# Shared expert in two halves, another order of weight buffers and early row gathers in a routed feed-forward kernel

### What is the reference?

```python
def ffn(h):                                  # h: 2048 tokens x 1024
    scores = sigmoid(h @ router_w.T)         # 32 experts in 4 groups
    idx = top4(scores within the best 2 groups)
    w = 2.5 * scores[idx] / sum(scores[idx])
    mixed = sum(w[k] * down[idx[k]] @ (silu(gate[idx[k]] @ h) * (up[idx[k]] @ h)) for k in range(4))
    shared = (silu(h @ sg.T) * (h @ su.T)) @ sd.T      # inner width 1024, an expert's is 512
    return mixed + shared

x = x + 0.5 * ffn(layernorm(x))
x = x + attention(layernorm(x))              # one head of 128, causal
x = x + 0.5 * ffn(layernorm(x))
```

### What does the change do?

The shared stage goes half by half: all four token blocks with the half `a` = 0 of the inner width (16 steps), then all four with `a` = 1. A down block now covers one token block and one half (4 matmuls to a sum where it was 8), so `x_sb` is added to in 64 pieces, not 32, and a tile of `x_sb` is final only in the second half. `hfm` holds 4 chunks, not 8; two of the row gather buffers have memory of their own (`xg3`), and five row gathers are issued ahead of the weights, not three. The six weight buffers are given to the lanes in another order, with other waits; the shared weights are loaded half by half. Eight of the 32 copies go into the last slots of the first sparse stage.

```diff
@@ -97,15 +97,16 @@
     xln = sb("xln", [128, 2 * 1024], BF16)
     wT_sb = [sb(f"wT{b}", [128, 12288], BF16) for b in range(3)]
     x_b = x_sb[:, :].bitcast(BF16)
-    wL = [x_b[:, 0:12288], wT_sb[1][:, 0:12288], x_b[:, 12288:24576],
-          wT_sb[0][:, 0:12288], wT_sb[2][:, 0:12288], xfm[:, 0:12288]]
+    wL = [wT_sb[1][:, 0:12288], wT_sb[0][:, 0:12288], x_b[:, 0:12288],
+          x_b[:, 12288:24576], wT_sb[2][:, 0:12288], xfm[:, 0:12288]]
     mgb = [wT_sb[b][:, 0:8192].bitcast(F32) for b in (0, 2)]
     xg2 = sb("xg2", [128, 1024], BF16)
     xgT = sb("xgT", [128, 2 * 1024], BF16)
     sG = sb("sG", [128, IC * NTW], BF16)
-    hfm = sb("hfm", [128, 2 * IC * NTW], BF16)
-    xg = [xln[:, 0:1024], xln[:, 1024:2048], xg2[:, :]] + [
-        hfm[:, 1024 * i:1024 * (i + 1)] for i in (1, 2, 3)]
+    hfm = sb("hfm", [128, IC * NTW], BF16)
+    xg3 = sb("xg3", [128, 2048], BF16)
+    xg = [xln[:, 0:1024], xln[:, 1024:2048], xg2[:, :], xg3[:, 0:1024],
+          xg3[:, 1024:2048], hfm[:, 1024:2048]]
     hb = [sG[:, 1024:1536], sG[:, 1536:2048]]
     hT = [hfm[:, 0:512], hfm[:, 512:1024]]
     qfm = wT_sb[1][:, 0 * T:1 * T]
@@ -258,11 +259,11 @@
         i_.then_inc(S["rt_r"], 1)
 
     def pe_shared_gu(te, inv, q):
-        nt, a, c = q // 8, q // 4 % 2, q % 4
+        a, nt, c = q // 16, q // 4 % 4, q % 4
         i = 32 * inv + q
         wT = wT_sb[2 * a]
         gps, ups = pGU[2 * (q % 2)], pGU[2 * (q % 2) + 1]
-        if q in (0, 4):
+        if q in (0, 16):
             te.wait_ge(S[f"w_gu{a}"], 16 * (inv + 1))
         if i >= 2:
             te.wait_ge(S["sh_act"], i - 1)
@@ -285,36 +286,36 @@
                 start=(kk == 0), stop=(kk == KC - 1))
         i_.then_inc(S["sh_u"], 1)
 
-    def pe_shared_down(te, inv, nt):
-        te.wait_ge(S["sh_mul"], 32 * inv + 8 * (nt + 1))
-        if nt == 0:
-            te.wait_ge(S["w_dn0"], 16 * (inv + 1))
-            te.wait_ge(S["w_dn1"], 16 * (inv + 1))
+    def pe_shared_down(te, inv, blk_):
+        a = blk_ // 4
+        te.wait_ge(S["sh_mul"], 32 * inv + 4 * (blk_ + 1))
+        if blk_ % 4 == 0:
+            te.wait_ge(S[f"w_dn{a}"], 16 * (inv + 1))
         for gi in range(2 * NSUB):
             s_, h2 = gi // 2, gi % 2
-            D = 32 * inv + 8 * nt + gi
+            D = 64 * inv + 8 * blk_ + gi
             if D >= 2:
                 te.wait_ge(S["sh_acc"], D - 1)
-            for ac in range(2 * IC):
-                o = 8192 + 1024 * (ac % 4) + 512 * h2
+            for c in range(IC):
+                o = 8192 + 1024 * c + 512 * h2
                 i_ = te.matmul(
                     pD[gi % 2][:, 0:512],
-                    hfm[:, NTW * ac + 128 * s_:NTW * ac + 128 * (s_ + 1)],
-                    wT_sb[2 * (ac // 4)][:, o:o + 512], start=(ac == 0), stop=(ac == 7))
+                    hfm[:, NTW * c + 128 * s_:NTW * c + 128 * (s_ + 1)],
+                    wT_sb[2 * a][:, o:o + 512], start=(c == 0), stop=(c == IC - 1))
             i_.then_inc(S["sh_d"], 1)
 
     def pe_shared(te, inv):
         for q in range(32):
             pe_shared_gu(te, inv, q)
-            if q in (8, 16, 24):
-                pe_shared_down(te, inv, q // 8 - 1)
+            if q >= 4 and q % 4 == 0:
+                pe_shared_down(te, inv, q // 4 - 1)
             if 12 <= q < 20:
                 for t in range(2 * q - 24, 2 * q - 22):
                     pe_rows(te, inv, t)
             if q == 8:
                 pe_rank(te, inv)
-        pe_shared_down(te, inv, 3)
-        te.wait_ge(S["sh_acc"], 32 * (inv + 1))
+        pe_shared_down(te, inv, 7)
+        te.wait_ge(S["sh_acc"], 64 * (inv + 1))
         te.wait_ge(S["rt_row"], inv + 1)
 
     def pe_sp_xtr(te, inv, k):
@@ -817,11 +818,14 @@
         elif q == 20:
             dve_slots(v, dv, inv)
 
-    def dve_shared_acc(v, inv, nt):
+    def dve_shared_acc(v, inv, blk_):
         for gi in range(2 * NSUB):
-            t, h2 = NSUB * nt + gi // 2, gi % 2
+            D = 64 * inv + 8 * blk_ + gi
+            t, h2 = NSUB * (blk_ % 4) + gi // 2, gi % 2
             xsub = x_sb[:, 1024 * t + 512 * h2:1024 * t + 512 * (h2 + 1)]
-            v.wait_ge(S["sh_d"], 32 * inv + 8 * nt + gi + 1)
+            v.wait_ge(S["sh_d"], D + 1)
+            if blk_ >= 4:
+                v.wait_ge(S["sh_acc"], D - 31)
             v.scalar_tensor_tensor(out=xsub, in0=pD[gi % 2][:, 0:512], scalar=0.5,
                                    in1=xsub, op0=ALU.mult,
                                    op1=ALU.add).then_inc(S["sh_acc"], 1)
@@ -831,15 +835,15 @@
             dve_bias(v)
         for q in range(32):
             i = 32 * inv + q
-            if q in (8, 16, 24):
-                dve_shared_acc(v, inv, q // 8 - 1)
+            if q >= 4 and q % 4 == 0:
+                dve_shared_acc(v, inv, q // 4 - 1)
             dve_route_step(v, dv, inv, q)
             v.wait_ge(S["sh_u"], i + 1)
             v.wait_ge(S["sh_act"], i + 1)
-            v.tensor_mul(out=hfm[:, NTW * (q % 8):NTW * (q % 8 + 1)],
+            v.tensor_mul(out=hfm[:, NTW * (q % 4):NTW * (q % 4 + 1)],
                          in0=pGU[2 * (q % 2) + 1][:, 0:NTW],
                          in1=sG[:, NTW * (q % 4):NTW * (q % 4 + 1)]).then_inc(S["sh_mul"], 1)
-        dve_shared_acc(v, inv, 3)
+        dve_shared_acc(v, inv, 7)
 
     def dve_sp_xt(v, inv, k):
         J = NSCHED * inv + k
...
@@ -1115,17 +1120,18 @@
         g.wait_ge(S["rt_row"], inv + 1)
         for p in range(3):
             g.wait_ge(S[f"ln_st{p}"], 16 * LNS[p] * (inv + 1))
-        for k in range(3):
+        for k in range(5):
             pool_sp_x(g, inv, k, bound)
         for k in range(NL):
-            if k == 0:
+            if k == 1:
+                g.wait_ge(S["sh_d"], 64 * inv + 32)
+            elif k == 2:
                 g.wait_ge(S["xs_a"], 96 * (inv + 1))
-            elif k == 2:
+            elif k == 3:
                 g.wait_ge(S["xs_b"], 96 * (inv + 1))
-            elif k == 3:
-                g.wait_ge(S["sh_d"], 32 * (inv + 1))
-                for x in range(3, XB):
-                    pool_sp_x(g, inv, x, bound)
+            elif k == 4:
+                g.wait_ge(S["sh_d"], 64 * (inv + 1))
+                pool_sp_x(g, inv, 5, bound)
             pool_sp_w(g, inv, k, bound, 0)
             if inv == 1 and k == 0:
                 g.wait_ge(S["w_cv"], 16 * NR)
@@ -1143,6 +1149,8 @@
                     g.wait_ge(S["sp_d"], 2 * J)
                     pool_sp_w(g, inv, m - 1 + NL, bound, 1)
                 pool_sp_out(g, inv, m - 1, bound)
+            if inv == 0 and m in TAIL:
+                pool_convert(g, TAIL[m], TAIL[m] + 1)
         pool_sp_out(g, inv, NSCHED - 1, bound)
         if inv == 0:
             for w_in, w_sb_ in ((wq_in, wqb), (wk_in, wkb), (wv_in, wvb)):
@@ -1153,19 +1161,18 @@
             g.wait_ge(S["mg_acc"], 4 * TT)
             for a in range(2):
                 pool_shared_w(g, a, 0, 8192, "gu")
-            for a in range(2):
                 pool_shared_w(g, a, 8192, 12288, "dn")
-            pool_convert(g, 8, 16)
+            pool_convert(g, 16, 24)
             g.wait_ge(S["ln_x"], 3 * TT - 2)
-            pool_convert(g, 16, NR)
+            pool_convert(g, 24, NR)
 
     def pool_program(g):
         pool_setup(g)
         g.wait_ge(S["ln_x"], TT - 4)
         pool_shared_w(g, 0, 0, 8192, "gu")
         g.wait_ge(S["ln_x"], TT)
+        pool_shared_w(g, 0, 8192, 12288, "dn")
         pool_shared_w(g, 1, 0, 8192, "gu")
-        pool_shared_w(g, 0, 8192, 12288, "dn")
         pool_shared_w(g, 1, 8192, 12288, "dn")
         pool_convert(g, 0, 8)
         bound = {"out": g.to_reg(4 * T - 1), "tok": g.to_reg(T - 1),
@@ -1185,7 +1192,7 @@
 
     def sp_spill(sy, inv):
         for t in range(TT):
-            sy.wait_ge(S["sh_acc"], 32 * inv + 2 * (t + 1))
+            sy.wait_ge(S["sh_acc"], 64 * inv + 32 + 2 * (t + 1))
             done = "xs_a" if t < 6 else "xs_b" if t < 12 else "xs_c"
             sy.dma_start(out=xs_d[128 * t:128 * (t + 1), :],
                          in_=x_sb[:, 1024 * t:1024 * (t + 1)]).then_inc(S[done], 16)
@@ -1226,6 +1233,7 @@
         sy.wait_ge(S["y_st"], 16 * TT)
 
     POOL_IDENT = 2
+    TAIL = {80 + 2 * i: 8 + i for i in range(8)}
     POOL_XG2 = 3
     POOL_CONSTS = 19
     LNS = (6, 5, 5)
```

More of the change, by code:

```diff
@@ L1047, in pool_setup @@
         n(g.memset(xg2[:, :], 0.0))
+        g.memset(xg3[:, :], 0.0)
         n(g.memset(maskq[:, :], 0.0))
```

### Where does the old version spend its time?

One profiled execution on the slowest core, in us unless ns is written; L12 is line 12 of the kernel. 1 busy time (PEld: TensorE's weight loads), 2 busy tenths in 40 slices (PEclk: granted clock), 3 DMA queues, 4 the chain that ended last, 5 costly groups with the idle time before them and its releaser, 6 DMA issues.

```text
span 2511.5 us, 30297 instructions; the slowest of 8 cores (2460.5 to 2511.5 us)
## 1 busy us (share of the span) xinstructions
PE 1730.5 (69%) x9563; PEld 843.0 (34%) x9739; DVE 893.5 (36%) x1599; ACT 518.6 (21%) x846; POOL 801.6 (32%) x836
## 2 busy tenths in 40 slices
PE   2979758587887858822474879869597788789200
PEld 1434324243443324411222434334243344344100
DVE  4564212121222212248657665212122222222355
ACT  5101112121222212212335201112122222222000
POOL 0001325354554534410000101336264465465000
PEclk9989979788999979965685899989798899899655
DMA  8976989999999998069794999999999899981598
GB/s 231 142 132 113 193 187 190 191 202 198 194 189 215 206 182 199 27 211 307 220 153 82 161 124 159 220 214 211 220 221 218 221 200 188 228 214 31 197 316 298
DMA packets 139754, 477.29 MB, mean 190 GB/s; under 512 B 63557, under 2 KB 63685, under 8 KB 121170
## 3 DMA queue, kind: packets, MB, share of 16 engines
q0 software_dynamic: 104400, 349.49, 71.9%
q1 hardware_dynamic: 33026, 117.45, 13.7%
q10 hardware_dynamic: 2176, 8.39, 1.1%
HBM read 1344.41 MB, written 167.77 MB: 602 GB/s over the span
## 4 chain that ended last, share of the span: by engine, by line
PE 36%; DMA 29%; DVE 12%; another core or an unknown queue 11%; issue 7%; ACT 2%; POOL 1%; DVEq 0%; ACTq 0%; SPq 0%; POOLq 0%
DMA x_sb<-wch,idxwi 13%; PE pa L364 8%; DMA x_sb<-xs_d 8%; PE pa L375 7%; PE pb L348 6%; DMA wT<-wch,idxwi 5%; PE pb L300 4%; DVE x_sb L884 4%; PE pa L282 2%; PE pa L270 2%; DMA xfm<-wch,idxwi 2%; PE pb L325 2%; DMA xln_d<-xln 1%; PE pb L334 1%
## 5 line engine op out<-in xcount | busy, mean ns | idle before, releaser
L857 DVE COPY hfm<-pb 128x512 bf16<-128x512 bf16 x192 | 81.6, 425 | 827.9 <-PE pb L334 579.8
L364 PE MATMUL pa<-wT,xgT 128*128 128x512 bf16 x766 | 208.2, 420 | 130.9 <-DMA wT<-wch,idxwi 119.6
L993 ACT COPY x_sb<-pb 128x512 f32<-128x512 f32 x256 | 146.5, 587 | 485.7 <-PE pb L348 369.4
L1003 ACT ACTIVATE sG<-pa 128x512 bf16<-128x512 f32 x192 | 115.1, 600 | 511.2 <-PE pa L364 420.9
L348 PE MATMUL pb<-wT,hfm 128*128 128x512 bf16 x768 | 188.3, 389 | 33.8 <-DVE hfm L857 23.6
L884 DVE SCALAR_TENSOR_TENSOR x_sb<-wT,w4a,x_sb 128x1024 f32<-128x1024 f32 x128 | 164.4, 1284 | 124.2 <-DMA x_sb<-xs_d 113.4
L1086 POOL DMA_INDIRECT xln<-xln_d,rowi x64 | 66.0, 1031 | 444.6 <-issue 154.4
L872 DVE TENSOR_TENSOR sG<-pa,sG 128x512 bf16<-128x512 f32 x192 | 132.2, 689 | 211.8 <-remote 102.5
L849 DVE COPY xgT<-pb 128x1024 bf16<-128x1024 bf16 x192 | 132.6, 690 | 166.5 <-remote 72.9
L375 PE MATMUL pa<-wT,xgT 128*128 128x512 bf16 x768 | 185.2, 385 | 0.0
L364 PE MATMUL pa<-x_sb,xgT 128*128 128x512 bf16 x512 | 134.4, 410 | 63.3 <-DMA x_sb<-wch,idxwi 50.3
(11 more groups left out here) (207 smaller groups left out, 2367.9 us busy)
## 6 DMA issues: line engine op xcount, KB each, us to landing
wT<-pout_d SPq DMA_DIRECT2D x32, 2048.0 KB, 10.4
wcache<-wch POOLq DMA_DIRECT2D x32, 1024.0 KB, 64.7
xs_d<-x_sb SPq DMA_DIRECT2D x32, 512.0 KB, 30.5
x_sb<-xs_d SPq DMA_DIRECT2D x32, 512.0 KB, 12.0
x_sb<-x ACTq DMA_DIRECT2D x8, 1024.0 KB, 17.2
wT<-wsh POOLq DMA_DIRECT2D x4, 2048.0 KB, 16.7
y<-x_sb SPq DMA_DIRECT2D x16, 512.0 KB, 14.0
xln_d<-xln SPq DMA_DIRECT2D x22, 256.0 KB, 3.0
```

The costliest lines, as they stand in the source:

```text
L364: i_ = te.matmul(pGU[k % 2][:, 0:512], xT[:, 128 * kk:128 * (kk + 1)], wL[b][:, 512 * kk:512 * (kk + 1)], start=(kk == 0), stop=(kk == KC ...
L993: s.copy(out=mixsc[q][:, 512 * h2:512 * (h2 + 1)], in_=pD[h2][:, 0:512]).then_inc(S["sp_ev"], 1)
```

### How long did it take before?

| what | value |
|---|---|
| median of 3 runs (lowest to highest) | 2514.45 us (2495.37 to 2528.22) |
| the profiled execution's own time | 2513.07 us |
| its span, slowest core (all cores) | 2511.5 us (2460.5 to 2511.5) |
| TensorE matmul busy | 1730.5 us, 69% |
| VectorE / ScalarE / GpSimd busy | 893.5 / 518.6 / 801.6 us |
| software DMA queue (gathers, copies, stores by rows) | 349.49 MB, 71.9% of 16 engines |
| hardware DMA queue of SyncE and ScalarE | 117.45 MB, 13.7% |
| chain that ended last | TensorE 36%, DMA 29%, VectorE 12% |

### What happened to the run time?

Change in run time: +2.1%.

The changed kernel takes 2565.01 us (median, lowest 2561.04) where the kernel before takes 2513.98 us: a ratio of 1.021, 95% interval 1.0164 to 1.0257. It is slower, by 51 us; whether by more than 2% this interval leaves open. Run once more on another chip it was 1.0325 times the kernel before (1.0261 to 1.0389). In some executions the cores of one die run at a lower clock and take longer; those are left out of every ratio and mean here.

What follows compares the result with a forecast made beforehand. The prediction took the kernel, where the change acts, to be bound by the weight gathers on the DMA engines. It summed 2514 + 20 (two stages after absorption) - 6 (copies moved) = 2528 us, range 2480 to 2560.

Steps and rivals of the forecast that it cites:

- The index comes 7 us later: At the index step, q = 20, five down blocks stand ahead, not two; the gathers start 7 us later.
- The added sums cost 1 us a stage, VectorE barely keeps up: Shared stages: 32 extra adds cost VectorE 22 us a stage, a sum takes 0.87 us; 1 us a stage lost.
- Spills move 11 us of DMA work into the full stretch: Half of the 16 spills ran in idle time before the indices; now 11 us fall into 225 to 250 us.
- The third weight comes 10 us earlier: Issued behind the spills, it waits for six tiles, not twelve: about 10 us earlier, worth perhaps 5 us.
- Part of 28 us is absorbed, net 20 us for the two stages: Net 14 us a stage, 28 us in two; where TensorE ends a stage part is absorbed, leaving 20 us.
- The copies fit and give 6 us: Eight copies fit where the DMA share is 0.05; layernorm and second shared stage lose them, giving 6 us.
- The way to be slower by over 2%, 2568 us: Nothing absorbed, 8 us a stage of TensorE waiting for VectorE, 10 us lost at the merge: 2568 us; chance 0.11.

### Why was the prediction wrong?

The forecast was 2528 us, within 2480 to 2560; measured were 2565 us. The direction was right. Two terms were far too small, the delay of the routing's indices and the cost of the eight copies, and the absorption that was counted on did not come.

**The main cause is that the DMA engines, which set the pace of the sparse stage, are left idle for longer ahead of it: the indices that the gathers need come 21 us late in both parts, not 7, and half of the spills no longer run in the idle time before them.** Slot 80, up to which the DMA engines are nearly full, is 23 us late in the first part and 17 in the second: 40 of the 59.5 us that the cores lose on average. In the first part the engines are busy for the same time (867.6 us, was 866.6) and idle for 69.1 us, was 47.3. That is 12 us more up to 135 us behind the stage's start, where spills used to run, 14.5 us more from 135 to 160, where gathers used to run, and 5 us less from there on.

Three experiments bear on it. With the index 32 us late in the kernel before, the kernel lost 36 us in the cores' mean on its chip, a little over half of the delay of the two parts (its shared stages also ended 5 to 7 us later). With the index put 12 us earlier in the changed kernel the loss was 49 us, not 58. With the shared stage made 20 us longer and the index left in its place, the kernel lost 12 us. The changed kernel has both, 21 us for the index and 15 to 19 for the end of the stage. Scaled to these, the first and the third of them give some 24 and 9 to 11 us of the 40, an estimate that takes the loss to be proportional to the delay. The spills' share is read from the traces alone; no run separates it.

**The second cause are the eight copies, 26 us.** The forecast put them where the DMA share is 0.05 and gave them a gain of 6 us. That share was read from the last 50 us of one core, which is the emptiest of the eight: in slots 80 to 95 its engines were busy for 13 of 95 us, on another core for 57 of 97 us, on average for 36.7 of 95.0. The copies need some 80 us of the 16 engines, and the average room is 58. With the copies alone put into the kernel before, slot 80 to 95 took 109 us instead of 95 and the merge began 30 us behind slot 95 instead of 19, and in the second half nothing came back. With them put back in the changed kernel both stretches returned to 94 and 19 us. In the changed kernel the merge begins 12.8 us later behind slot 95. Some 8 us of that is the last stores, which GpSimd issues as it does the copies: the merge's loads, which wait for them, are asked for 13 us behind slot 95, not 5. By the Trainium skill, "DMA: Bandwidth & Descriptors", section Issuing engines are not separate DMA queues, DMAs of all issuing engines run on the same 16 DMA engines and interleave; the traces agree, as the merge's loads come from SyncE and the copies from GpSimd, and from those loads to the first add it is 17.6 us, was 13.1.

Point by point:

- *The index comes 7 us later.* It came 21 us later, in both parts. The forecast counted the half down block more that lies ahead of step 20, and not that VectorE's adds of a down block now stand ahead of the last routing piece in the same step: with that piece put ahead of them the index came 12 us earlier. TensorE's waits on VectorE in the first shared stage grew from 21 to 30 us (core 2), and a down block takes 8.2 us, not 6.9.
- *The added sums cost 1 us a stage, VectorE barely keeps up.* Wrong in size. With two banks a sum of four matmuls takes 1.02 us and not 0.87: 0.69 us of add, 0.87 of matmuls and the two hand-overs, divided by two. A third bank brought it to 0.87, shortened the stage by 5 us and gave the kernel nothing, so this term is not what decided.
- *Spills move 11 us of DMA work into the full stretch.* Right for the first part: from 60 to 135 us behind the stage's start the spills' queue took 10.2 us of the engines and takes nothing now. In the second part it comes to less, some 3 us of work more behind the index, as copies kept the engines busy ahead of it in the kernel before. That the spills now also hold up the fourth weight (asked for 36 us later behind the stage's start in the first part, 22 in the second) left no idle time: from 185 to 300 us in the first part the engines are full.
- *The third weight comes 10 us earlier.* It came 11 us later in the first part and 8 in the second, since the six tiles that it waits for are spilled only in the second half of the width.
- *Part of 28 us is absorbed, net 20 us for the two stages.* 40 us in the cores' mean; in the first part the idle time added up to 135 and from 135 to 160 us is 27 us, and 5 of them come back.
- *The copies fit and give 6 us.* They cost 26 us; from the first merge to the end the kernel before with the copies moved takes 1383 us, was 1382.
- *The way to be slower by over 2%, 2568 us.* The time is near the measured one; its terms are not, and that is luck: it had 10 us at the merge, where there are 13, nothing between slots 80 and 95, where there are 12 to 15, and 8 us a stage for short sums, which a third bank did not give back.

Open: how much of the delay is due to the spills alone; a kernel with the spills spread otherwise wasn't tried. The slots' other order of buffers and the two more row gathers ahead weren't tried alone; the latter put 2.6 us more of issue between the index and the first weight.

### What carries over to other kernels?

In a stage that the DMA engines bound, ask first when they can start on its work and what used to fill them until then: idle time added ahead of the stage was lost nearly in full here (22 of 27 us in the first part), while the load that was issued 36 us late cost nothing by itself, as others kept the engines full. A low DMA share on one core is no room for more transfers: add up the free time of the stretch on every core, and set it against the time that the transfers take. Halving the work of a sum halves the time in which its evacuation must come round; count hand-overs, not only the busy times of the two engines.

### What did the runs show of the hardware?

- The hand-over between TensorE and VectorE, which no row of the kernel before showed: with two banks and four matmuls to a sum, two sums take 2.04 us; 0.69 us of add and 0.87 us of matmuls (half of the 1.73 us that eight took) leave 0.48 us for the two hand-overs. The next add on VectorE starts 0.17 us behind the last even when its input is ready.
- A copy of 2 MB of f32 in HBM to 1 MB of bf16 takes some 10 us of all 16 DMA engines: with eight of them the engines are busy for 250 us from slot 80 to the end of the merge, without them for 169. They cost the slots beside them 12 to 15 us on average, nothing on the core whose engines were busy for 13 of 95 us there, and the start of the merge 11 to 13 us.
- The same 163 MB between the start of the first shared stage and slot 80 took 857 and 863 us of the DMA engines in the two kernels that ran on the fastest chip, and 866 to 876 us in the nine others.
- The same kernel before had cores' means of 2464, 2484 and 2491 us on three chips; a loss of 10 us can be told only within one chip.
